# Key tiles of each head group taken in the order 0, 3, 1, 2

**Profiler page.** The page is one execution under the profiler, slowest core; times in us unless marked ns, Lnnn a source line. Parts: engine busy times, 40 slices in busy tenths (PEclk is TensorE's granted clock), DMA queues, the critical chain, the costliest instruction groups (busy, mean ns, idle before and its releaser), DMA issues.

```text
span 2367.6 us, 36486 instructions
## 1 busy us (share of the span) xinstructions
PE 2240.9 (95%) x13600; PEld 1042.4 (44%) x13600; DVE 1466.5 (62%) x2901; ACT 1008.8 (43%) x1499; POOL 76.8 (3%) x80
## 2 busy tenths in 40 slices
PE   2859999999999999999999999999999999999988
PEld 1334444444444444444444444444444444444444
DVE  2556666757666675766657576666757666574543
ACT  2433426353443535344253534425353443535432
POOL 1000000000000000000000000000000000000000
PEclk7676999999999999999999999999999999999999
DMA  3120000000000000000000000000000000000000
GB/s 128 64 89 28 19 10 27 11 28 19 28 19 10 27 11 28 19 28 19 10 24 14 28 19 28 19 10 25 13 28 19 28 19 2 30 16 19 1 9 11
DMA packets 43342, 58.20 MB, mean 25 GB/s; under 512 B 4144, under 2 KB 32176, under 8 KB 43184
## 3 DMA queue, kind: packets, MB, share of 16 engines
q1 hardware_dynamic: 43184, 55.80, 6.9%
HBM read 30.10 MB, written 8.39 MB: 16 GB/s over the span
## 4 chain that ended last, share of the span: by engine, by line
PE 82%; issue 8%; DVE 6%; ACT 2%; SPq 1%; POOL 0%; DMA 0%; DVEq 0%; POOLq 0%; ACTq 0%
PE ps L867 43%; PE ps L815 11%; PE ps L953 8%; PE ps L826 8%; DVE mx L654 4%; PE ps L930 2%; PE ps L790 2%; PE ps L752 2%; PE ps L836 2%; PE ps L769 1%; PE ps L777 1%; PE ps L783 1%; SPq L243 1%; ACT xnT L338 1%; ACT hid_a L407 0%
## 5 line engine op out<-in xcount | busy, mean ns | idle before, releaser
L654 DVE TENSOR_REDUCE mx<-ps 128x2 f32<-128x256 f32 (+3 forms) x512 | 401.4, 822 | 168.1 <-PE ps L953 159.3
L867 PE MATMUL ps<-hid_b,h_sb 128*128 128x512 f16 x2048 | 481.2, 380 | 0.0
L428 ACT ACTIVATE tmp<-ps,s_sb 128x512 f32<-128x512 f32 x256 | 176.0, 687 | 713.4 <-PE ps L867 709.0
L867 PE MATMUL ps<-hid_a,h_sb 128*128 128x512 f16 x2048 | 447.7, 379 | 1.7 <-DVE tmp L573 1.6
L375 ACT ACTIVATE hid_b<-ps 128x1024 f32<-128x1024 f32 (+3 forms) x512 | 327.7, 706 | 202.8 <-PE ps L815 197.8
L867 PEld LDWEIGHTS ps<-hid_b,h_sb 128*128 128x128 f16 x2048 | 182.0, 98 | 287.3 <-issue 64.0
L867 PEld LDWEIGHTS ps<-hid_a,h_sb 128*128 128x128 f16 x2048 | 199.9, 98 | 245.8 <-issue 10.9
L953 PE MATMUL ps<-k,q 20*128 20x128 f32 (+3 forms) x2048 | 262.8, 518 | 39.8 <-DMA q<-rot 25.0
L815 PE MATMUL ps<-q,k 21*128 21x512 f32 (+3 forms) x2048 | 280.3, 496 | 9.9 <-DVE mx L654 5.1
L867 PE MATMUL ps<-turned,w_sb 128*128 128x512 f16 x1024 | 236.2, 382 | 7.5 <-DVE tmp L573 7.5
L826 PE MATMUL ps<-hid_b,v_sb 128*17 128x512 f32 (+3 forms) x2048 | 198.9, 461 | 10.1 <-issue 7.3
(11 more groups left out here) (95 smaller groups left out, 1788.3 us busy)
## 6 DMA issues: line engine op xcount, KB each, us to landing
xt<-in_x SPq DMA_DIRECT2D x16, 512.0 KB, 3.9
hid_a<-in_h SPq DMA_DIRECT2D x16, 512.0 KB, 3.8
k<-rot SPq DMA_DIRECT2D x256, 32.0 KB
q<-rot SPq DMA_DIRECT2D x256, 32.0 KB
x1n<-in_x SPq DMA_DIRECT2D x16, 512.0 KB, 3.8
out<-tmp SPq DMA_DIRECT2D x16, 512.0 KB, 3.0
hid_a<-in_w SPq DMA_DIRECT2D x6, 512.0 KB, 5.3
q<-mt SPq DMA_DIRECT2D x32, 16.0 KB
```

Source lines behind the costliest of these rows:

```text
L428: nc.scalar.activation(tmp[:, m % 2, :], ps[:, m % banks, :], ACT.Gelu, scale=s_sb[:, n, m:m + 1]).then_inc(done, 1)
L654: nc.vector.tensor_reduce(negmax[g // 2][:, 2 * pair:2 * pair + 2, g % 2, t], ps[:, max_bank(u, pair, f):max_bank(u, pair, f) + 2, 0:n], A ...
L867: last = nc.tensor.matmul(out_, lhs, rhs, start=(k == 0 and n == 0), stop=(k == src.shape[1] - 1 and n == len(pairs) - 1), skip_group_chec ...
```

**Old kernel.**

- median of three runs: 2366.8 us (2363.19 to 2373.81)
- the profiled execution: 2369.55 us, span 2367.6 us
- TensorE matmuls busy: 2240.9 us (95%)
- ScalarE busy: 1008.8 us (43%)
- VectorE busy: 1466.5 us (62%)
- scores, L815, TensorE: 280.3 us
- weighing, L826, TensorE: 198.9 us
- exponentials, L375, ScalarE: 327.7 us
- chain that ended last: L815, L826: 11%, 8% of the span

**Computes.**

```python
# x: 16 sequences of 512 tokens, 256 features; 16 heads of 16
x = x + _layernorm(attn(_layernorm(x)))
x = x + _layernorm(ffn(_layernorm(x)))
# attn: q = rope(xn @ wq); lat = xn @ w_down; k = rope(lat @ wk_up); v = lat @ wv_up
scores = jnp.einsum('bqhd,bkhd->bhqk', q, k) * scale
allowed = pages[None, :] <= pages[:, None]          # pages of 64 tokens
attn = jax.nn.softmax(jnp.where(allowed, scores, min), axis=-1)
out = jnp.einsum('bhqk,bkhd->bqhd', attn, v).reshape(B, T, E) @ wo
# ffn: 256 -> 1024 gated by silu, two layers 1024 -> 1024 with gelu, 1024 -> 256
```

**Modification.** The key tile of step gk is no longer gk modulo 4 but the entry of an order, in the scores, in the exponentials and in the weighing. The sum of a group starts with the first tile of the order and stops with the last.

```diff
--- before.py
+++ after.py
@@ -42,6 +42,7 @@
 ROWS = ROW_MAX + 1
 MOVES = 16 * D // 2
 SLOT_BANKS = (2, 6, 0)
+KEY_ORDER = (0, 3, 1, 2)
 PAIRS = 2 * NG * TT
 CUT = KF // 2
 LN = TT + 7
@@ -366,7 +367,7 @@
                 if u == 0 and not later(b):
                     act.wait_ge(rows_set, 8)
                 gk = u // 2
-                bank, n = SLOT_BANKS[u % 3], T - P * (gk % TT)
+                bank, n = SLOT_BANKS[u % 3], T - P * KEY_ORDER[gk % TT]
                 act.wait_ge(st_ps, PAIRS * b + u + 1)
                 if gk >= 2 or later(b):
                     act.wait_ge(av_done, STEPS * b + gk - 1)
@@ -792,7 +793,7 @@
                 last.then_inc(qk_ps, 1)
 
             def scores(b, u, f_before=None):
-                g, k = u // 2 // TT, u // 2 % TT
+                g, k = u // 2 // TT, KEY_ORDER[u // 2 % TT]
                 bank, n = SLOT_BANKS[u % 3], T - P * k
                 if u == 0:
                     pe.wait_ge(mrow_in[0], 16 * (b + 1))
@@ -817,14 +818,14 @@
                 last.then_inc(st_ps, 1)
 
             def weigh(b, gk):
-                g, k = gk // TT, gk % TT
+                g, k = gk // TT, KEY_ORDER[gk % TT]
                 n = T - P * k
                 pe.wait_ge(exp_done, PAIRS * b + 2 * gk + 2)
                 if k == 0 and (g or later(b)):
                     pe.wait_ge(o_sb, NG * b + g)
                 for h in range(HG):
                     last = nc.tensor.matmul(ps[h * COL:h * COL + VW, 4, k * P:T], v_sb[:, k, h * NG + g, :],
-                                            probs[:, gk % 2, h, 0:n], start=(k == 0), stop=(k == TT - 1),
+                                            probs[:, gk % 2, h, 0:n], start=(k == KEY_ORDER[0]), stop=(k == KEY_ORDER[-1]),
                                             skip_group_check=True)
                 last.then_inc(av_done, 1)
 
```

**Effect.** Change in run time: +2.5%.

The changed kernel takes 2426.32 us (2424.98 to 2430.66), the kernel before in the same comparison 2364.99 us: a ratio of 1.0253 (1.0228 to 1.0279), 61 us slower, and 6 us above the range that was given.

The account below looks back on a forecast made before the run. TensorE and ScalarE alternating in attention, neither free, were taken as the bound. Per batch 0.8 + 0.5 + 0.5 + 0.7 = 2.5 us, 16 batches 40 us, lowered to 35: 2402 us, range 2383 to 2420.

Parts of the forecast that it names:

- The direction and the loop: Attention head group without transposes, wide weighing to wide weighing: 7.6 us, 0.8 more than 6.83; chance of slower 0.89.
- the estimated terms: In the attention loop: 384-wide scores until their exponential about 1.03 us, two exponentials about 1.5, weighing of 384 about 0.8.
- The groups with transposes: Attention head groups holding the previous group's four transposes: about 0.5 us more each, part of the transposes lying in waiting time.
- inside the new wait: Waiting time expected on TensorE in the lengthened attention loop, taking in part of the transposes; growth there about 0.5 us.
- The last group and the end of a sequence: End of each batch's attention: last group ends some 0.5 us later, last weighing of 256 columns, not 128, adds 0.2.
- What was taken off for starts: Whole kernel: the sum of 40 us over 16 batches lowered to 35 us for starts that the rows don't resolve.
- The rival that the prediction named: Attention: banks level the steps, a group grows only 0.1 us, kernel about 2373 us; chance within half a per cent 0.08.

**Why the prediction was right in its direction and too low.**

**Main cause.** The order 0, 3, 1, 2 puts the 384-wide key tile third in each head group, where the 256-wide one had been. That place closes the loop: TensorE weighs the 512-wide tile, only then scores the third tile, ScalarE exponentiates it, and only then come its weighing and the next group's wide scores. The wide scores start 4.88 us after the wide weighing where they had started at 4.02; with 64 groups (16 sequences of 4) these 0.86 us are 55 of the 61 us. Other orders of the same four tiles point the same way: with a 128-wide third tile (512, 384, 128, 256) the kernel took 0.992 of the time before, with 256 columns 1 (the kernel before) and 1.010 (512, 128, 256, 384), with 384 columns 1.022 (512, 256, 384, 128) and 1.025 (the change, 512, 128, 384, 256). Each of them moves another tile as well, and the third place is not all: with the 256-wide tile third but the narrow one still second, a group with transposes took 7.77 us and not 7.34.

That the wait for the third tile's exponentials is what costs was shown on the changed order itself. With the third tile's scores issued ahead of the wide weighing, and room in the probability buffers for its exponentials, a group at full clock fell from 8.20 to 7.57 us, and one without transposes from 7.68 to 6.98. With the scores moved alone, and no room for the exponentials, one without transposes took 7.96 us at a mean grant of 0.98. Neither made the kernel faster (2432.8 and 2598.2 us), as TensorE's clock fell in both.

**The direction and the loop: right.** The prediction had TensorE and ScalarE alternate in a loop that the wide tile closes, and expected the group without transposes to go from 6.83 to 7.6 us. It went to 7.68, and the estimated terms came out one by one: from the third tile's scores to their exponential 1.04 us (1.03 expected), from there to its weighing 1.57 (1.5), from there to the wide scores 0.77 (0.8). The part from wide scores to wide weighing, taken over unchanged, stayed at 3.32 us.

**The groups with transposes: the step that failed.** The prediction charged them 0.5 us each, because TensorE would do part of the transposes "inside the new wait". They lost 0.86. There was no such wait on TensorE: from the wide weighing to the wide scores its matmuls follow one another without a gap. The second pair of the fourth tile may be scored only once the third tile's first exponential has freed its slot, so it started 0.70 us after the first pair, and in that time the first pair alone kept the engine busy. Two pairs issued together take 0.65 us for 256 columns; one after the other they took 1.33. The other changes on that stretch of TensorE's work are a scored width of 384 + 256 columns in place of 256 + 128, worth 0.38 us at the speed of pairs together (0.86 + 0.65 against 0.65 + 0.48), and a weighing of 128 in place of 256 columns among those ahead of the wide scores, 0.2 us less: 0.68 + 0.38 - 0.2 = 0.86. When the transposes were moved ahead of both pairs, so that the exponential was there when the pairs came, the group fell from 8.20 to 7.67 us and the kernel to 2410.6 us. When they were put between the two pairs, which stay one after the other there, it only fell to 8.12 us, and the kernel took 2435.7 us.

The Trainium skill says on its page "TensorE: Matmul & The Clock Gate", section "The mechanism", that matmuls placed in different row groups of the array run concurrently. The trace agrees: the four heads lie in four groups of 32 partitions, and four of them took 0.65 us together where two alone took 0.63. The wait between the pairs takes half of that away.

**The last group and the end of a sequence.** Expected were 0.5 us for the last group and 0.2 for the longer last weighing. The last group, whose end sets free the feed-forward products, lost 0.86 like the others (from its wide weighing to the feed-forward product 4.88 us, from 1529.70 to 1534.58, after 4.02, from 1207.05 to 1211.07), for the same reason; the last weighing took 0.55 in place of 0.35. So a sequence lost 3.6 us where 2.5 had been summed: 0.85 + 3 x 0.86 + 0.2. The start of one wide first weighing to that of the next sequence gives the same, 137.9 us before and 141.5 after.

**What was taken off for starts.** The prediction lowered its sum from 40 to 35 us. No row stood behind these 5 us, and the profiles point the other way. The windows of the second attention, before and after (busy us by engine, then the granted clock), show it at a lower clock in the profiled run after:

```profile
214.00:250.00 36.00, 36.00 (x291) 12.55 (x286) 10.19 (x29) 23.58 (x37) 1.06 (x1) 0.89 0.09 30
```

```profile
214.00:262.00 48.00, 46.95 (x270) 15.39 (x267) 8.18 (x25) 22.24 (x34) 1.07 (x1) 0.53 0.07 23
```

The clock is 0.89 and 0.53. The third sequence's first wide weighing comes 15.7 us later (371.43 and 355.72), and 3.6 us for each of two sequences explain 7.2 of that. Against the other 8.5 us the profiled run before has five groups of 1.5 us more at a lower clock after its third sequence, and the one after has two. 16 x 3.6, about 58 us, is what the groups and the sequences' ends explain; the remaining 3 are of the size of these clock stretches. Whether the change brings on the lower clock of the second attention is not shown: there is one profile of each kernel, and with the order 512, 128, 256, 384 two of the three groups timed there ran at the full clock.

**The rival that the prediction named.** That the banks would level the steps, a group growing by only 0.1 us, did not happen: a growth of 0.82 to 0.86 us stands in every group that ran at the full clock in both profiles.

**What to carry to other kernels.**

In a loop where two engines alternate with a lookahead of two tiles, don't sum the work per step: follow the tile whose input is issued just behind the longest step, and try the narrowest tile there (here 512, 384, 128, 256: 7.09 us a group against 7.34 and 8.20, and 2351.5 us for the kernel, 0.992 of the time before). Ask of small matmuls that share the array whether a wait separates them, since half a set can take as long as the whole; filler work goes ahead of such a wait and of the whole set. Read the busy time by shape, as the same instructions can cost nearly twice as much after a reordering.

**What the runs showed of the hardware that was not expected.**

Two pairs of 256-wide scores took 0.65 us together and 0.70 + 0.63 us apart; for 128 columns the busy time of 416 matmuls rose from 28.3 to 49.6 us when the pairs came apart.

TensorE's granted clock turned against a shorter schedule. With the third tile scored ahead of the wide weighing a group at full clock went from 8.20 to 7.57 us, but the clock fell to its lower level, 1.2 GHz, once or more in every sequence, 1.6 us lost each time, and the kernel took 2432.8 us. With the exponentials made to wait for the weighing as well, the mean grant from 360 to 2360 us was 0.90, and the kernel took 2598.2 us. Groups of both runs have the same gaps in TensorE's work at full clock: 0.99 us ahead of the first 384-wide scores of a sequence, 0.42 ahead of those of the next group. The Trainium skill's page "TensorE: Matmul & The Clock Gate" describes in its section "A second HAM failure mode: psum-queue depth-cycling" a clock that alternates between its two levels because of small idle gaps between groups of matmuls; in these two runs gaps and a falling clock do go together. Other runs here do not bear it out as the cause. With the order 512, 128, 256, 384 every group from 360 to 2200 us has a gap of 0.5 us ahead of the next wide weighing, and the grant was 1.00 throughout; the kernel before has no gap in its groups and lost its clock in five of them; the changed kernel has gaps of 0.5 us too and lost it in two. What brings the clock down stays open.
